# Attention context one step later and ahead of the scores, the norm's variance and spread moved, the last down-projection block by block

**Profile.** The page is one execution under the profiler, slowest core; times in us unless marked ns, Lnnn a source line. Parts: engine busy times, 40 slices in busy tenths (PEclk is TensorE's granted clock), DMA queues, the critical chain, the costliest instruction groups (busy, mean ns, idle before and its releaser), DMA issues. The chain is left out here.

```text
span 875.2 us, 23294 instructions
## 1 busy us (share of the span) xinstructions
PE 818.2 (93%) x9010; PEld 554.1 (63%) x9010; DVE 618.1 (71%) x1230; ACT 587.4 (67%) x1749; POOL 501.3 (57%) x239
## 2 busy tenths in 40 slices
PE   6799999999999999988979988999999999999987
PEld 5476656666666666644558656766766666666663
DVE  3899878888899997537172367786767767686733
ACT  1468888787878888524522228877878787878761
POOL 4988858676676766020000059885868576776700
PEclk9999999999999999999998999999999999999999
DMA  6233311112121201055684412111211112111201
GB/s 208 67 81 98 134 37 39 42 33 50 25 52 23 50 23 40 7 135 143 156 236 120 170 37 49 38 44 32 50 32 43 37 38 50 25 39 25 50 21 41
DMA packets 55841, 57.32 MB, mean 65 GB/s; under 512 B 5386, under 2 KB 40628, under 8 KB 55348
## 3 DMA queue, kind: packets, MB, share of 16 engines
q1 hardware_dynamic: 55732, 55.84, 24.4%
HBM read 27.25 MB, written 3.41 MB: 35 GB/s over the span
## 5 line engine op out<-in xcount | busy, mean ns | idle before, releaser
L1057 POOL TENSOR_TENSOR rn<-smax,exp_half 128x16 f32<-128x16 f32 x64 | 187.6, 2932 | 21.4 <-DVE smax L934 19.6
L814 ACT ACTIVATE arena<-bank,mx 128x128 f32<-128x128 f32 x512 | 181.1, 406 | 1.2 <-DVE mx L904 1.2
L1067 POOL TENSOR_TENSOR arena<-arena,rn 128x1024 f32<-128x1024 f32 x64 | 121.9, 1905 | 99.0 <-DVE arena L916 96.5
L1050 POOL TENSOR_TENSOR arena<-arena 128x1024 f32<-128x1024 f32 x64 | 151.2, 2362 | 45.6 <-DVE arena L895 45.5
L379 POOL TENSOR_TENSOR rstd<-vare,exp_half 128x4 f32<-128x4 f32 x28 | 29.5, 1054 | 192.1 <-DVE vare L373 192.1
L814 ACT ACTIVATION_READ_ACCUMULATOR arena<-bank,mx 128x1 f32 x512 | 126.2, 246 | 0.0
L795 ACT ACTIVATE vk<-bank 128x512 f32<-128x512 f32 x64 | 38.2, 597 | 87.5 <-PE bank L491 87.5
L893 DVE TENSOR_TENSOR arena<-bank,arena 128x512 f32<-128x512 f32 x128 | 87.4, 683 | 11.9 <-PE bank L480 11.5
L904 DVE TENSOR_REDUCE mx<-bank 128x4 f32<-128x512 f32 x128 | 82.3, 685 | 17.8 <-PE bank L536 16.8
L423 PE MATMUL bank<-arena,w 128*128 128x512 f32 (+1 forms) x192 | 87.7, 602 | 2.0 <-DVE xa L390 0.9
L916 DVE TENSOR_TENSOR arena<-arena,rsum 128x512 f32<-128x512 f32 x128 | 82.8, 689 | 2.2
(11 more groups left out here) (173 smaller groups left out, 1524.9 us busy)
## 6 DMA issues: line engine op xcount, KB each, us to landing
vk<-vk SPq DMA_DIRECT2D x128, 128.0 KB, 2.3
arena<-kpad SPq DMA_DIRECT2D x32, 512.0 KB, 7.2
arena<-xa SPq DMA_DIRECT2D x32, 128.0 KB, 2.3
arena<-xb SPq DMA_DIRECT2D x32, 128.0 KB, 2.3
arena<-in_wqkv SPq DMA_DIRECT2D x4, 768.0 KB, 5.0
rotd<-arena SPq DMA_DIRECT2D x1, 2048.0 KB, 7.1
arena<-rotd SPq DMA_DIRECT2D x2, 1024.0 KB, 9.2
x_main<-in_x SPq DMA_DIRECT2D x4, 256.0 KB, 3.9
```

The source lines that it names most:

```text
L814: last = act.activation(prob[:, r, j, :], SC[r][:, j * P:(j + 1) * P], ACT.Exp, bias=mx[:, 4 * r + j:4 * r + j + 1], accum_out=esum[:, t % ...
L1050: pool.tensor_tensor(t1[t % 2], t1[t % 2], t2[t % 2], ALU.add).then_inc(s_add, 1)
L1057: pool.tensor_tensor(rn[:, :], smax[:, t % 2, :], exp_half[:, :], ALU.pow).then_inc(s_rn, 1)
L1067: pool.tensor_tensor(qkn[t % 2].rearrange("p (h d) -> p h d", d=DH), t1[t % 2].rearrange("p (h d) -> p h d", d=DH), bc(rn[:, :].unsqueeze( ...
```

**Starting point.**

- median of 3 runs: 878.53 us (877.2 to 878.96)
- profiled execution, its own time: 877.15 us
- its span: 875.2 us
- TensorE (PE) busy: 818.2 us, 93%
- VectorE (DVE) busy: 618.1 us, 71%
- ScalarE (ACT) busy: 587.4 us, 67%
- GpSimd (POOL) busy: 501.3 us, 57%
- power of the norm on POOL, line 379: 28 times, 1054 ns each
- power of the attention's norm on POOL, line 1057: 64 times, 2932 ns each

**Reference program.**

```python
x = x + 0.5 * _L0_ffn_ref(_layernorm(x), wqkv, ...)   # stack, m = 0
x = x + _L0_attn_ref(_layernorm(x), ...)              # mixer
x = x + 0.5 * _L0_ffn_ref(_layernorm(x), wqkv, ...)   # stack, m = 1

def _layer(x, wqkv, qs, ksc, wo, lg, lb, w1, b1, w2, b2):   # twice per stack
    h = shift_token(x)
    q, k, v = jnp.split(h @ wqkv, 3, axis=-1)               # then to 8 heads
    q = l2norm(q) * qs
    k = l2norm(k) * ksc
    q, k = rotary_xpos(q, k)
    o = local_attention(q, k, v)                            # softmax, window 64
    x = x + o @ wo
    h = shift_token(x)
    mu = h.mean(-1, keepdims=True)
    var = h.var(-1, keepdims=True)
    h = (h - mu) / jnp.sqrt(var + 1e-05) * lg + lb
    a, g = jnp.split(h @ w1 + b1, 2, axis=-1)
    return x + (a * gelu(g)) @ w2 + b2
```

**Patch.**

- The context of a tile is computed at step k-4 of its tile instead of k-3, between the values and the scores, and ScalarE's copy of it stands between the squares of queries and keys instead of behind the exponentials. A fourth values buffer keeps the values alive for it.
- The norm works in OT instead of OB. Its variance matmuls go from the norm's step, behind the down-projection's place, to the next step, ahead of the values. Its spread goes from ahead of the values to behind the scores. VectorE's first operation of it and GpSimd's power move along.
- The up blocks run in the order 0, 1, 2 instead of 0, 2, 1 (the last two chunks of a stack keep the old order), so the scores wait for all three gates.
- The last down-projection of a stack goes to TK, each of its three matmuls waiting for its own gate. The bias and the skip are added beforehand (`prepare_last`), and one VectorE operation instead of two stands behind it (`finish_last`).

```diff
--- before.py
+++ after.py
@@ -33,14 +33,15 @@
 ROW = PAD + N
 RUN = DEPTH * TILES
 LCHUNKS = DEPTH * CHUNKS
-HB_ORDER = (0, 2, 1)
+HB_ORDER = (0, 1, 2)
+LAST_ORDER = (0, 2, 1)
 NORMS = CHUNKS + LCHUNKS + CHUNKS
 
 
 C_ID, C_CEN, C_ONE, C_W = 0, P, 2 * P, 2 * P + 1
 NPAR = 10
 
-INITS = 11
+INITS = 12
 DIN, NS = 2 * D, 16
 GC = P // NS
 GR = DIN // GC
@@ -103,7 +104,7 @@
         exp_half = sb("exp_half", [P, 2 * H])
         vk = sb("vk", [P, 2 * T])
         kT = vk[:, 0:1024].rearrange("p (j s c) -> p j s c", j=4, s=4)
-        v, vmix = ([vk[:, at + INNER * i:at + INNER * (i + 1)].rearrange("p (h d) -> p h d", h=H) for i in range(3)]
+        vmix, v = ([vk[:, at + INNER * i:at + INNER * (i + 1)].rearrange("p (h d) -> p h d", h=H) for i in range(3)]
                    for at in (1024, 1024 + 3 * INNER))
         ssum = sb("ssum", [P, 2 * H])
         smax = sb("smax", [P, 2, 2 * H])
...
@@ -194,6 +195,7 @@
         qT = take(4, P)
         prob = take(2, 4, P)
         pT = take(2, 4, P)
+        v.append(take(H, DH))
         take = carver(XS_AT, XT_AT)
         gel = take(FB, CHUNK)
         hid = take(FB, CHUNK)
@@ -424,20 +426,34 @@
             last.then_inc(s_ag, 1)
 
         def down_blocks(pe, l):
-            for u, f in enumerate(HB_ORDER):
+            for u, f in enumerate(LAST_ORDER):
                 w = HB[f][1]
                 last = pe.matmul(OB[:, :], w2[0:w, l, f, :], hid[0:w, f, :], start=(u == 0), stop=(u == FB - 1))
             last.then_inc(s_down, 1)
 
+        def block_order(cg):
+
+            return HB_ORDER if cg % LCHUNKS < LCHUNKS - 2 else LAST_ORDER
+
+        def last_downs(pe, m, us):
+            cg = LCHUNKS * (m + 1) - 1
+            for u in us:
+                f = LAST_ORDER[u]
+                w = HB[f][1]
+                pe.wait_ge(s_hid, FB * cg + u + 1)
+                last = pe.matmul(TK[:, :], w2[0:w, DEPTH - 1, f, :], hid[0:w, f, :], start=(u == 0), stop=(u == FB - 1))
+            if FB - 1 in us:
+                last.then_inc(s_down, 1)
+
         def gelu_block(act, cg, u):
-            l, f = cg % LCHUNKS // CHUNKS, HB_ORDER[u]
+            l, f = cg % LCHUNKS // CHUNKS, block_order(cg)[u]
             w = HB[f][1]
             act.wait_ge(s_ag, FB * cg + u + 1)
             act.activation(gel[0:w, f, :], UP[f][1][0:w, :], ACT.Gelu,
                            bias=b1c[0:w, l, 1, f:f + 1]).then_inc(s_gel, 1)
 
         def gate_block(dve, cg, u):
-            l, f = cg % LCHUNKS // CHUNKS, HB_ORDER[u]
+            l, f = cg % LCHUNKS // CHUNKS, block_order(cg)[u]
             w = HB[f][1]
             dve.wait_ge(s_gel, FB * cg + u + 1)
             dve.scalar_tensor_tensor(out=hid[0:w, f, :], in0=UP[f][0][0:w, :], scalar=b1c[0:w, l, 0, f:f + 1],
@@ -452,6 +468,28 @@
                 dve.wait_ge(s_fin, cg + 1)
                 dve.scalar_tensor_tensor(out=main(q), in0=xcols(xa, q), scalar=0.5, in1=main(q),
                                          op0=ALU.mult, op1=ALU.add).then_inc(s_mac, 1)
+
+
+        linked = [0]
+
+        def link(dve, ins):
+
+            linked[0] += 1
+            ins.then_inc(s_link, 1)
+            dve.wait_ge(s_link, linked[0])
+
+        def prepare_last(dve):
+
+            q = CHUNKS - 1
+            link(dve, dve.tensor_scalar(xcols(xa, q), xcols(xb, q), par[:, DEPTH - 1, 2:3], 0.5, ALU.add, ALU.mult))
+            dve.tensor_tensor(main(q), main(q), xcols(xa, q), ALU.add).then_inc(s_fin, 1)
+
+        def finish_last(dve, m):
+            cg = LCHUNKS * (m + 1) - 1
+            dve.wait_ge(s_down, cg + 1)
+            dve.wait_ge(s_fin, cg + 1)
+            dve.scalar_tensor_tensor(out=main(CHUNKS - 1), in0=TK[:, :], scalar=0.5, in1=main(CHUNKS - 1),
+                                     op0=ALU.mult, op1=ALU.add).then_inc(s_mac, 1)
 
 
         def macaron_pe(pe, m):
@@ -516,7 +554,7 @@
                     pe.wait_ge(s_exp, t)
                 c = downs_at(k)
                 if c is not None:
-                    pe.wait_ge(s_hid, FB * (c0 + c) + 2)
+                    pe.wait_ge(s_hid, FB * (c0 + c) + FB)
                 first = int(s % SEQ_TILES != 0)
                 for w in range(2):
                     for r in range(2):
@@ -567,16 +605,14 @@
                 pe.wait_ge(s_vm[t % 3], 32 * (t // 3 + 1))
                 if t:
                     pe.wait_ge(s_eo, t)
-                if norm_at(m, k) is not None:
-                    pe.wait_ge(s_vare, norm_at(m, k)[0] + 1)
-                if norm_at(m, k - 1) is not None:
-                    pe.wait_ge(s_yn, norm_at(m, k - 1)[0] + 1)
+                if downs_at(k - 1) is not None:
+                    pe.wait_ge(s_fin, c0 + downs_at(k - 1) + 1)
                 if downs_at(k) is not None:
-                    pe.wait_ge(s_fin, c0 + downs_at(k) + 1)
+                    pe.wait_ge(s_hid, FB * (c0 + downs_at(k)) + 2)
                 for j in range(4):
                     for r in range(2):
                         h = 2 * j + r
-                        for w, vv in ((0, vmix[t % 3]), (1, v[t % 3])):
+                        for w, vv in ((0, vmix[t % 3]), (1, v[t % 4])):
                             last = pe.matmul(OB[DH * r:DH * (r + 1), j * P + WIN * w:j * P + WIN * (w + 1)],
                                              vv[:, h, :], pT[:, r, j, WIN * w:WIN * (w + 1)],
                                              start=True, stop=True, skip_group_check=True)
@@ -589,6 +625,10 @@
                 pe.wait_ge(s_eo, t + 1)
                 if t:
                     pe.wait_ge(s_res, t)
+                if norm_at(m, k) is not None:
+                    pe.wait_ge(s_csb, norm_at(m, k)[0] + 1)
+                if norm_at(m, k - 1) is not None:
+                    pe.wait_ge(s_yn, norm_at(m, k - 1)[0] + 1)
                 if downs_at(k) is not None:
                     pe.wait_ge(s_hid, FB * (c0 + downs_at(k)) + FB)
                 if m == 0 and i == 0:
@@ -600,25 +640,23 @@
 
             def center_chunk(k):
                 n, outer, c = norm_at(m, k)
-                if done(k - 4):
-                    pe.wait_ge(s_eo, t0 + done(k - 4))
+                if done(k - 5):
+                    pe.wait_ge(s_res, t0 + done(k - 5))
+                if m == 0 and k == 4:
+                    pe.wait_ge(s_bc, 1)
                 if n:
                     pe.wait_ge(s_yn, n)
-                if c:
-                    pe.wait_ge(s_fin, c0 + c)
                 if outer is not None:
                     ready(outer)
-                    norm_center(pe, n, OB, main(outer))
+                    norm_center(pe, n, OT, main(outer))
                 else:
                     pe.wait_ge(s_hsh, 32 * (c0 + c + 1))
-                    norm_center(pe, n, OB, hsh)
+                    norm_center(pe, n, OT, hsh)
 
             def spread_chunk(k):
                 n = norm_at(m, k)[0]
-                if done(k - 3):
-                    pe.wait_ge(s_eo, t0 + done(k - 3))
                 pe.wait_ge(s_vare, n + 1)
-                norm_spread(pe, n, OB)
+                norm_spread(pe, n, OT)
 
             def ups(c, k):
                 l = c // CHUNKS
@@ -632,18 +670,20 @@
                         pe.wait_ge(s_sqk, t0 + done(k))
                     elif f == 1:
                         pe.wait_ge(s_res, t0 + done(k - 4))
-                        pe.wait_ge(s_eo, t0 + done(k - 3))
+                        pe.wait_ge(s_eo, t0 + done(k - 4))
                     else:
                         pe.wait_ge(s_exp, t0 + done(k - 2))
                     up_block(pe, l, f)
 
             def downs(c):
                 pe.wait_ge(s_hid, FB * (c0 + c) + FB)
+                pe.wait_ge(s_eo, t0 + done(4 * c + 6))
                 down_blocks(pe, c // CHUNKS)
 
             def bias_up():
 
                 pe.wait_ge(s_w1, 16 * (DEPTH + 1))
+                pe.wait_ge(s_yn, norm_at(0, 2)[0] + 1)
                 for l in range(DEPTH):
                     for f, (at, w) in enumerate(HB):
                         for g in range(2):
@@ -670,21 +710,24 @@
                 if live(k):
                     queries_keys(k)
                 if norm_at(m, k - 1) is not None:
-                    spread_chunk(k - 1)
+                    pe.wait_ge(s_res, t0 + done(k - 5))
+                    norm_var(pe, norm_at(m, k - 1)[0], OT)
                 if live(k - 1):
                     values(k - 1)
                 if k == 1:
                     keep_clock(pe, 9)
                 if norm_at(m, k) is not None:
                     center_chunk(k)
+                if live(k - 4):
+                    context(k - 4, k)
                 if live(k - 2):
                     scores(k - 2, k)
+                if norm_at(m, k - 1) is not None:
+                    spread_chunk(k - 1)
                 if live(k - 3):
                     prob_transposes(k - 3)
                 if downs_at(k) is not None:
                     downs(downs_at(k))
-                if norm_at(m, k) is not None:
```

(54 more changed lines are left out.)

**Outcome.** Change in run time: +2.8%.

The changed kernel takes 902.35 us (median of 4 runs, 899.14 to 906.5), the kernel before 877.87 us (median of 4). The ratio is 1.0275, 95% interval 1.0241 to 1.031: slower by about 24.5 us. The profiled execution of the changed kernel took 906.5 us, its span is 904.4 us.

What follows compares the result with a forecast made beforehand. TensorE was taken to bound both attention stacks. The terms -2.5 (end) - 3 (small waits) + 8.6 (loop) + 1.5 (norm) sum to +4.6 us, so 883 us, between 871.5 and 893, with chance 0.52 for slower.

Steps and rivals of the forecast that it cites:

- both mechanisms: Two predicted losses in the attention stacks: the longer loop through the query copy, +8.6 us, and the norm's tight chain, +1.5 us.
- the term for the norm's chain: Attention norms: variance, VectorE, GpSimd's power and spread must fit inside one step; 0.1 us for each of 16 norms, +1.5 us.
- The context's loop: Attention-only steps: values wait for the query copy behind later exponentials; about 0.54 us longer in some 16 steps, +8.6 us.
- the third gate: Up blocks before the scores: the earlier third gate that the scores need is there in time; no cost given.
- The last down-projection: End of the program: two of three blocks slip under the third's gelu and gate, one VectorE operation goes; -2.5 us.
- The 3 us of small waits: First stack and the start: the later variance and context can fill small waits, which may give 3 us.

**Why the prediction was wrong.**

It said slower, by 5 us to 883 us, with 893 as the upper bound; the kernel became 24.5 us slower, 902.35 us. The direction was right and both mechanisms were named, but the term for the norm's chain was far too small.

- **Main cause, and the step that failed: rstd comes late.** The prediction saw that variance, VectorE's operation, GpSimd's power and the spread must now fit into one step, behind a late reciprocal, and put an estimate of 0.1 us for each of 16 norms on it, 1.5 us in all (the product is 1.6), without a working. TensorE's waits for rstd went from 4.9 to 19.1 us, and with only the norm's timing undone the kernel takes 882.92 instead of 902.35 us: the term, with the lower clock that came along, is 19.4 us. Two things were missing. The queues in front of two links of the chain: in the steady part VectorE reads the variance 1.8 us after it is there, behind the scaling of the probabilities and a rotation, and the power starts when a 1.9 us scaling is through, which makes a wait of 0.57 us per norm. And the first steps: the norms of steps 0, 2 and 4 of each stack move too (20 norms, not 16), and where there is no context yet, and in the very first no scores, TensorE has little between the variance and the spread; one such norm waited 3.04 us.
- **Where the norm's term falls.** Between the profiled executions with and without the norm's new timing lie 24.5 us: 6.8 us in steps 8 to 31 of the two stacks, 9.5 us in their first eight steps, 5.8 us between the first stack's last steps and the second stack, 2.4 us at the end. In the last two of these stretches more than half (3.2 and 1.7 us) is longer busy time of TensorE at a lower granted clock (0.96 against 0.98, and 0.96 against 0.99); why the rest of these two is lost stays open.
- **That it is the place in the queues** and not the delay by a step is shown by moving only VectorE's operation ahead of the rotation and GpSimd's power ahead of the scaling: the waits for rstd fall to 4.5 us and the kernel takes 883.49 us, with TensorE's order of the changed kernel.
- **The context's loop was there, but its price came out close partly by luck.** With the context ahead of the scores, the loop through the query copy was to grow by 0.54 us in each of 16 attention-only steps, 8.6 us in all. The distance of two values groups grew from 7.85 to 8.41 us, and the waits for the query copy from 4.5 to 16.6 us (21 times). With the norm's timing undone and the rest of the change in, the kernel takes 882.92 us; the kernel before with the new last down-projection alone takes 875.02 us. The 7.9 us between them are the context's move with its block order and the norm's bank, not split further. But in that kernel sixteen steady steps take 167.98 us where they took 166.61 us, 0.34 us and not 0.54 for every four steps with one attention-only step among them, so 4.1 us in the twelve periods; the other 3.8 us arise elsewhere. The prediction read the loop as exactly as long as TensorE's work because the weight load waited 0.57 us for the copy; that wait ran beside matmuls, and TensorE itself was not idle. Taking the context ahead of the values too brings the waits to 2.8 us but the time only to 881.42 us, as TensorE's busy time grows by 1.95 us in sixteen steps; so not all of the 7.9 us can be called waiting that one could win back.
- **The parts are coupled.** With the context alone undone the kernel takes 905.26 us. A late context copy then holds up the second up block, 5.3 us of waits, because the block order 0, 1, 2 gives that block the context's bank. With the norm's timing undone too it takes 887.09 us, still 12.1 us more than the kernel before with the new last down-projection alone. The prediction had looked only at the third gate and priced the new order at nothing.
- **The last down-projection was right.** Two of three blocks under the last gate and one operation less were to give 2.5 us. Alone in the kernel before it gives 2.65 us, and the stretch from the last gate to the end shrinks from 5.17 to 2.66 us.
- **The 3 us of small waits to be won do not show in the time.** TensorE's waits other than those for rstd and the query copy did fall, from 40.9 to 35.7 us, of which 1.6 us is the wait of the last down-projection for its gates. But the changed kernel loses 6.2 us in the first eight steps of the first stack, where part of the gain was looked for, and 7.0 us in those of the second.
- **The clock took a share**, which the prediction left out. The changed kernel's profiled execution had a mean granted clock of 0.979 and took 906.5 us; another execution of it had 0.988 and took 899.14 us. The kernel with the norm's timing undone took 882.0 us at 0.988. At that equal clock, in one execution of each, 17.1 us of the 19.4 us remain, and of the 24.5 us between the two profiled spans 17.4 us are idle time and 7.1 us busy time; so waits carry most of the loss and the clock a few microseconds of it.

The parts put together, 877.7 - 2.65 (the end) + 7.9 (context, block order, bank) + 19.4 (norm), give 902.4 us. They do so by construction, as each is the difference of two neighbouring kernels; 19.4 us is what the norm's timing costs on top of the rest.

**What to carry to other kernels.**

When a small result crosses three engines, price the chain by where its links stand in each in-order queue, link by link: a link starts at the end of its input or at the end of the work listed ahead of it, whichever is later. Do it once for the steady step and once for the first steps of the pipeline, where the work that hides the chain is missing. Before giving up a schedule that turned out slower, try to move the two or three short operations ahead of the long ones in the side engines' queues: here that returned 18.9 of 24.5 us without touching the engine that sets the time.

**What the runs showed of the hardware that was not expected.**

- TensorE's busy time depends on the order of the same matmuls: with the norm's timing undone, and the context's 128x64 matmuls moved between keys and values, both 512 columns wide, the 1697 instructions of sixteen steps took 168.33 us instead of 166.38. In the timeline of that kernel the queries come 0.86 us before the keys, but the keys 0.95 us before the context:

```profile
686.21 1.02 PE L518 MATMUL bank<-arena 128*128 128x512 f32 x2
687.07 1.02 PE L521 MATMUL bank<-arena 128*128 128x512 f32 x2
688.02 1.20 PE L616 MATMUL bank<-arena,vk 128*64 128x64 f32 x32
```

  The Trainium skill (TensorEngine Tiling (Array Packing), Key Properties) says that a change of tiling mode drains TensorE; the 0.09 us at this change of shape agree, but no run isolated it.
- Twice at the start of the second stack a wait of TensorE of over 2 us (2.29 us for rstd, 2.11 us for the query copy) was followed by a stretch at the lower clock (mean 0.59 in one stretch of 10 us), so that the matmuls behind it were slow as well. With only VectorE's operation on the variance and GpSimd's power moved forward in their queues, the stretches from 520 to 560 us, that kernel's start of the second stack, are all at 1.00, and the first eight steps of the stack have 52.9 us of busy time instead of 58.1 us. But such a wait does not settle it: with the context alone undone TensorE waits up to 2.3 us for rstd in the same steps, 4.9 us in all, and the granted clock is 1.00 in every stretch from 510 to 580 us, and the kernel before, with no such wait for rstd there, had 0.85 in one stretch. What makes the clock fall was not isolated.
